# A gated delta rule layer on one core: the root of beta in keys and values, the inverse multiplied from the right, and smaller pieces in the hand-written order

## The chip, the cores and the metric

The kernel runs on one core of a Trainium2 chip, in one launch. The metric is the device time in microseconds. A core has five engines that run their own instruction streams and wait for each other by semaphores: PE (TensorE, the matmuls), DVE (VectorE), ACT (ScalarE), POOL (GpSimd) and SP, which here only issues DMAs. All arithmetic is in float32.

## What is computed

The input has 2 sequences of 2048 rows with 256 columns. The first layer is a delta rule attention with 4 heads of 64 columns, in chunks; the second part is two layers of windowed attention with a gated feed-forward block. Cut to what matters, the first layer is

```python
q, k, v = (silu(silu(short_conv(x @ W))) for each of Wq, Wk, Wv)     # 4 taps
q, k = l2norm(q), l2norm(k)
beta = sigmoid(x @ Wb)
v, k_beta = v * beta, k * beta
attn = inverse of (1 + strict_lower(k_beta @ k.T))                    # per chunk
u, w = attn @ v, attn @ k_beta
for each chunk:
    u_adj = u - w @ S
    o = q @ S + lower(q @ k.T) @ u_adj
    S = S + k.T @ u_adj
o = mix of o and an exponential moving average of v; rms norm; @ Wo; + x; layer norm
```

## The kernel before

The delta rule layer works with chunks of 128 rows: 16 chunks of each of the two sequences. A **pair** `w` is chunk `w` of both sequences; `b` is the sequence, `g = w % 2` picks one of two sets of buffers. The work of a pair is cut into four stages, each a generator that yields after a **piece**:

- `projections` (P): the rows are transposed (L363), multiplied with the weights (L371, L379, L384), and ACT brings them to SBUF with the first tap applied (L708 to L716).
- `averages` and `products` (F, the front): DVE adds the other taps (L552), the activation and the moving average (L579). Then the gates are transposed (L397) and DVE makes beta and the mixing factors from them (L593 to L596). Queries, keys and values are transposed to rows, POOL raises the sums of squares to a power (L849), DVE scales queries and keys (L609), POOL multiplies the keys by beta into `kb` (L853). PE transposes `kb`, queries and keys (L355), ACT copies them to `tT` (L761, L764), and PE forms for each head the products `k kb^T` and `k q^T` (L423). The first goes to `LT` (ACT, L772), the second, masked, to `PT` (DVE, L618). POOL builds from `LT` the first step of the inverse, on 2 x 2 blocks (L876, L881, two instructions each).
- `doublings` (D): PE transposes `LT` (L435), ACT cuts six lower parts `L` out of it (L780). Six levels then double the blocks that are inverted. A level is, for each sequence: transpose and product on PE (L448, L450), a copy `T` on ACT (L787), a masked copy `G` on DVE (L626), a product on PE (L458), a subtraction on DVE (L633), and a copy of the other half on POOL (L896).
- `end` (E): `r = v beta - kb S` (L467, L641), `u = inverse r` (L476, L794), the output `q S + P u` (L483, L486), the addition `k^T u` to the state (L492, L651), the norms and the output projection (L504, L670, L679). SP stores the rows (L976).

In step `w` the engines do P of pair `w + 2`, F of pair `w + 1`, D of pair `w` and E of pair `w - 1`. The order of the pieces on each engine is written out by hand, one letter for a piece:

```python
ORDER_PE = "DEDEEDDDPPDPDEPPDDEPDDEPDDFDDEDDFDEEDDEDFDDFDFDDF"
ORDER_DVE = "EFEDFDDFFFFDDFDDEFDEDEDFDEDFDEDDFFDEDFDDDEDDFEDDF"
for whose in order.replace(" ", ""):
    next(pieces[whose], None)
```

An engine executes its pieces in that order, so a piece that waits holds back all that stand behind it. Before the step of the last pair POOL also prepares tables of the second part (`fill`, L918 to L943). The second part (lines from L1176 on) begins when the layer has ended; the change leaves it as it is.

## Time and profile before

| | |
|---|---|
| median of 3 runs (lowest, highest) | 2309.82 us (2308.35, 2310.03) |
| the profiled execution, its own time | 2308.79 us |
| its span, first to last instruction | 2307.0 us |
| PE busy over the span | 2096.2 us (91%) |
| DVE busy | 1693.8 us (73%) |
| ACT busy | 1263.8 us (55%) |
| POOL busy | 1222.3 us (53%) |

The span is the time from the first to the last instruction; the own time of the execution has 1.8 us more around it. "Busy" counts the time in which an engine executes an instruction. A share over the whole span mixes the two parts of the kernel, so the rows below are taken from the first part, and most of them from seven full steps of it.

### The profile page before, as it was taken

The page shows a single profiled execution, that of the slowest core. Times are in us where ns is not written, and L with a number is a line of the kernel's source. Part 1 is how long each engine was busy: PE and PEld are TensorE (multiplying, and loading weights), DVE is VectorE, ACT ScalarE, POOL GpSimd, SP SyncE. Part 2 cuts the span into 40 slices and gives each one's busy share as a digit, 9 for nine tenths or more (in the row PEclk, how much of TensorE's full clock was granted, in tenths as well). Part 3 has the DMA queues.
Part 4 walks back from the last instruction along what each step waited for, and adds up shares of the span by engine and source line. Part 5 has one row for each costly group of instructions (what it writes and reads, how often), then busy time and mean ns, then how long its engine had stood idle before and what let it go on. Part 6 is the DMA issues. An engine that isn't in the chain of part 4 may idle for free.

```text
span 2307.0 us, 59821 instructions
## 1 busy us (share of the span) xinstructions
PE 2096.2 (91%) x18784; PEld 1689.4 (73%) x18784; DVE 1693.8 (73%) x5146; ACT 1263.8 (55%) x3342; POOL 1222.3 (53%) x1810
## 2 busy tenths in 40 slices
PE   4799899899887599999999999999999999999997
PEld 3688888888876377777777777777767777777775
DVE  3698898898985367676767676767777777777774
ACT  3565565565543255555656555556555555555552
POOL 1555645645645345455555545555566565655552
PEclk9999999999999799999999999999999999999999
DMA  3000000000003200000000000000000000000000
GB/s 101 1 6 6 10 5 6 10 5 6 10 6 126 84 2 1 0 0 0 0 0 0 0 0 0 0 1 11 10 14 9 14 9 14 9 9 14 9 14 10
DMA packets 33478, 30.64 MB, mean 13 GB/s; under 512 B 10382, under 2 KB 32228, under 8 KB 33380
## 3 DMA queue, kind: packets, MB, share of 16 engines
q1 hardware_dynamic: 33380, 29.32, 4.0%
q8 instruction: 64, 1.05, 0.2%
q14 instruction: 34, 0.28, 0.0%
HBM read 20.92 MB, written 8.39 MB: 13 GB/s over the span
## 4 chain that ended last, share of the span: by engine, by line
PE 49%; ACT 5%; issue 5%; DVE 4%; POOL 2%; DVEq 1%; ACTq 0%; POOLq 0%
PE f_H L1305 12%; PE f_H L1317 8%; PE f_F L1186 6%; PE f_F L1187 6%; ACT L1595 3%; PE f_O L1248 3%; PE f_T L1234 3%; PE f_O L1262 3%; PE f_F L1196 2%; PE f_S L1221 2%; ACT f_E L1595 2%; PE f_H L1308 1%; PE f_H L1292 1%; POOL f_rstd L1720 1%; DVE f_E L1417 1%
## 5 line engine op out<-in xcount | busy, mean ns | idle before, releaser
L1403 DVE CUSTOM_DVE_ANT_0 f_masked<-r_mask,f_S 128x192 f32<-128x192 f32 x512 | 154.8, 349 | 151.7 <-PE f_S L1221 151.7
L1595 ACT ACTIVATE f_E<-f_masked,f_nmax 128x192 f32<-128x192 f32 x512 | 227.9, 446 | 25.4 <-DVE f_nmax L1403 17.8
L1417 DVE TENSOR_SCALAR f_E<-f_E,f_rsum 128x192 f32<-128x192 f32 x512 | 213.0, 457 | 9.1
L1672 POOL TENSOR_TENSOR f_rn<-f_rf,r_nhalf 128x8 f32<-128x8 f32 x128 | 214.0, 1672 | 10.7
L1711 POOL COPY f_V<-f_V 128x512 f32<-128x512 f32 x64 | 39.3, 615 | 299.2 <-PE f_O L1262 299.2
L1678 POOL TENSOR_TENSOR f_rot<-f_rc,f_rs 128x512 f32<-128x512 f32 x128 | 162.9, 1273 | 50.9 <-DVE f_rs L1389 50.9
L1424 DVE COPY f_ET<-f_T 128x384 f32<-128x384 f32 x256 | 140.7, 550 | 56.4 <-PE f_T L1234 53.4
L1305 PEld LDWEIGHTS f_H<-f_zT,f_w 128*128 128x128 f32 x1280 | 156.6, 194 | 33.2 <-DVE f_zT L1463 16.1
L1305 PEld LDWEIGHTS f_H<-f_zT,r_w 128*128 128x128 f32 x1280 | 154.9, 192 | 30.8 <-issue 15.3
L1554 ACT ACTIVATE f_sq<-f_F 128x512 f32<-128x512 f32 x128 | 76.5, 597 | 175.0 <-PE f_F L1187 175.0
L552 DVE SCALAR_TENSOR_TENSOR a_conv<-a_pre,a_cw,a_conv 128x256 f32<-128x256 f32 x288 | 150.6, 580 | 17.6 <-ACT a_prem L700 17.6
L1305 PE MATMUL f_H<-f_zT,f_w 128*128 128x128 f32 x1280 | 157.9, 279 | 3.1 <-DVE f_zT L1463 1.6
L1305 PE MATMUL f_H<-f_zT,r_w 128*128 128x128 f32 x1280 | 155.3, 276 | 0.0
L1234 PE MATMUL f_T<-r_ident,f_E 128*128 128x128 f32 x768 | 130.1, 279 | 26.4 <-DVE f_E L1417 25.5
L1234 PEld LDWEIGHTS f_T<-r_ident,f_E 128*128 128x128 f32 x768 | 91.3, 141 | 80.2 <-DVE f_E L1417 66.5
L1685 POOL TENSOR_TENSOR f_qk<-f_rot,f_rn 128x512 f32<-128x512 f32 x128 | 141.3, 1104 | 5.0
L458 PE MATMUL a_Q<-a_G,a_T 128*128 128x128 f32 x768 | 121.4, 285 | 22.1 <-DVE a_G L626 21.2
L1603 ACT ACTIVATE f_oT<-f_O 128x512 f32<-128x512 f32 x64 | 38.2, 597 | 176.7 <-PE f_O L1262 176.7
L1617 ACT ACTIVATE f_gel<-f_H,r_bias 128x128 f32<-128x128 f32 x320 | 96.7, 368 | 65.4 <-PE f_H L1305 64.7
L1473 DVE SCALAR_TENSOR_TENSOR r_uT<-f_H,r_bias,f_gel 128x128 f32<-128x128 f32 x320 | 93.8, 343 | 51.2 <-ACT f_gel L1617 42.6
L458 PEld LDWEIGHTS a_Q<-a_G,a_T 128*128 128x128 f32 x768 | 101.4, 193 | 36.9 <-issue 33.8
L1221 PE MATMUL f_S<-f_kT,f_qT 64*64 64x192 f32 (+2 forms) x3072 | 117.0, 279 | 4.5 <-DVE f_nmax L1403 1.6
(236 smaller groups left out, 6073.4 us busy)
## 6 DMA issues: line engine op xcount, KB each, us to landing
x_norm<-r_X SPq DMA_DIRECT2D x32, 128.0 KB, 1.7
f_xn<-x_norm SPq DMA_DIRECT2D x32, 128.0 KB, 2.1
out_dram<-f_y SPq DMA_DIRECT2D x32, 128.0 KB, 1.7
r_X<-in_x_dram SPq DMA_DIRECT2D x2, 1792.0 KB, 11.5
r_rope<-in_rope_dram SPq DMA_DIRECT2D x1, 2048.0 KB
r_wqkv<-in_wqkv_dram SPq DMA_DIRECT2D x1, 1536.0 KB
f_wqkv<-in_wqkv_dram SPq DMA_DIRECT2D x1, 1536.0 KB
r_w<-in_w_dram SPq DMA_DIRECT2D x1, 1364.0 KB
```

The lines of the kernel that those rows point to most:

```text
L458: mm = pe.matmul(Q[b][:, f * P:(f + 1) * P], T[b][:, f, :], G[b][:, f, :], start=True, stop=True)
L552: dve.scalar_tensor_tensor(out=acc, in0=src, scalar=weight, in1=acc, op0=ALU.mult, op1=ALU.add)\
L1221: mm = pe.matmul(S[e][half * HW:(half + 1) * HW, j * BAND + at:j * BAND + at + size], qT[rows, c, half * HW:(half + 1) * HW], kT[b][rows, ...
L1234: mm = pe.transpose(T[:, i * W:(i + 1) * W], shares[:, i * W:(i + 1) * W], ident[:])
L1305: mm = pe.matmul(bank[:, i * W:(i + 1) * W], w1[l][:, k, cols], zT[:, k, :], start=(k == 0), stop=(k == 1))
L1317: mm = pe.matmul(H0[:, 0:D], uT[0:rows_of(c), c, :], w2[l][0:rows_of(c), c, :], start=(c == 0), stop=(c == NU - 1))
L1403: low = dve.tensor_tensor_reduce(masked[g % 2][:, j, :], mask[:, window, j, :], S[j][:, (g % 2) * BAND:(g % 2 + 1) * BAND], 1.0, 3e38, ALU ...
L1417: share = dve.tensor_scalar(E[g % 2][:, j, :], E[g % 2][:, j, :], rsum[:, h:h + 1], None, ALU.mult)
L1595: e = act.activation(E[g % 2][:, j, :], masked[g % 2][:, j, :], ACT.Exp, scale=-1.0, bias=nmax[:, h:h + 1], accum_out=psum_e[:, h:h + 1])
L1672: pool.tensor_tensor(rn[:, part, :], rf[:, part, :], nhalf[:, 0:FH], ALU.pow).then_inc(rn_ready.sem, 1)
L1678: pool.tensor_tensor(rot[:, part, :], rc[:, part, :], rs[:, part, :], ALU.add).then_inc(rot_summed.sem, 1)
L1685: pool.tensor_tensor(qk[:, part, :].rearrange("p (h d) -> p h d", h=FH), rot[:, part, :].rearrange("p (h d) -> p h d", h=FH), along(rn[:, ...
```

## The change

- **The root of beta in keys and values.** Keys and values carry the square root of beta each, so `k kb^T` becomes `k' k'^T`, a symmetric matrix. POOL makes the root after both sequences' gates: a floor, a power 1/2, a half of it (three instructions of 8 columns), and multiplies the key part of the norms by it (one of 4 columns per sequence). `kb` on POOL, the second transposition of the keys (into FC), its copy L764, the transposition of `LT` (L435) with its bank of products, and one of four small gate instructions per sequence on DVE are gone. The lower parts `L` are cut out of `KK` in SBUF, one level at a time.
- **The share of the average on ACT.** `em` is made by ACT in one go, by four instructions of 64 columns with the mixing factor as scale, in place of a copy on ACT and a product on POOL.
- **The first step of the inverse** goes to a buffer `S0` of its own, of which only the odd columns change: two POOL instructions per sequence in place of four. The even columns are set once ahead of the loop.
- **Column halves.** The inverse times `r`, the masked products times `u` and the products for the state are cut into two matmuls each whose stationary operand has 64 columns and whose results lie on partitions 0 to 63 and 64 to 127. Of the state's products only the 64 x 64 blocks on the diagonal are formed.
- **Finer pieces and other orders.** Projections, averages, the output and the small norms yield more often, and all four orders are written anew.

The core of the diff:

```diff
-        ORDER_PE = "DEDEEDDDPPDPDEPPDDEPDDEPDDFDDEDDFDEEDDEDFDDFDFDDF"
+        ORDER_PE = "EDEDEPPDEPPPDEEPDDEEPPDPPDDPDFDEDDDEEDDFDFDDEDDFFDFDD"
...
         def buffer(g, b, i):
-            return Sx[b] if i % 2 else R[g][b]
+            return S0[b] if i == 0 else Sx[b] if i % 2 else R[g][b]
...
+        def column_halves(at):
+
+            return [(slice(i * DA, (i + 1) * DA), slice(at + i * DA, at + (i + 1) * DA)) for i in range(2)]
...
-                    pe.wait_ge(*kb_ready(w, b))
+                    pe.wait_ge(*qk_ready(w, b))
                     turn(FA, fam_full, bank_for_products(fam_read, fa_read, w, 1 + b),
-                         [x for f in range(2) for x in (kb[b][:, f * P:(f + 1) * P], qk[g][b][:, f * P:(f + 1) * P])])
-                    turn(FC, fcm_full, bank_for_products(fcm_read, fc_read, w, 3 + b),
-                         [qk[g][b][:, (2 + f) * P:(3 + f) * P] for f in range(2)])
-                    yield
...
-                for b in range(B):
-                    pe.wait_ge(*lt_ready(w, b, 1))
-                    pe.wait_ge(*R_ready(w - 1, b, NLEV - 1))
-                    for h in range(AH):
-                        mm = pe.transpose(Q[b][:, h * P:(h + 1) * P], LT[b][:, h, :], ident[:])
-                    mm.then_inc(q_full.sems[b], 1)
-                    yield
...
+                        pe.wait_ge(*L_ready(w, b, i))
...
-                        mm = pe.matmul(Z2[:, h * DA:(h + 1) * DA], R[g][b][:, h * P:(h + 1) * P], r[b][:, h, :], start=True, stop=True)
+                        for rows, at in column_halves(h * P):
+                            mm = pe.matmul(Z2[rows, h * DA:(h + 1) * DA], R[g][b][:, at], r[b][:, h, :], start=True, stop=True)
...
+                    for h in range(AH):
+                        for rows, at in column_halves(0):
+                            mm = pe.matmul(Z1[rows, h * DA:(h + 1) * DA], PT[g][b][:, h, at], u[b][:, h, :], start=False, stop=True,
...
+                        for e, (rows, at) in enumerate(column_halves(D + f * P)):
+                            mm = pe.matmul(Z2[rows, f * DA:(f + 1) * DA], qk[g][b][:, at], u[b][:, 2 * f + e, :], start=True, stop=True)
...
-                    dve.wait_ge(*beta_ready(w, b, 1))
+                    dve.wait_ge(*rooth_ready(w))
                     dve.tensor_tensor(vb[g][b][:].rearrange("p (h d) -> p h d", h=AH), FB[:, 0:D].rearrange("p (h d) -> p h d", h=AH),
-                                      along(beta[b][:, 1, :], DA), ALU.mult).then_inc(vb_ready.sems[b], 1)
+                                      along(rooth[:, b, :], DA), ALU.mult).then_inc(vb_ready.sems[b], 1)
...
+                    for h in range(AH):
+                        at = slice(h * DA, (h + 1) * DA)
+                        share = act.activation(em[g][b][:, at], FB[:, D + h * DA:D + (h + 1) * DA], ACT.Copy,
+                                               scale=mixs[g][b][:, 0, h:h + 1])
...
             def products(w, g):
                 for b in range(B):
+                    pool.wait_ge(*beta_ready(w, b))
+                pool.sem_inc(passed_pool, 1)
+                pool.tensor_scalar(floor[:], beta[:], 1e-30, None, ALU.max).then_inc(floor_ready.sem, 1)
+                pool.wait_ge(*floor_ready(w))
+                pool.tensor_tensor(root[:].rearrange("p b h -> p (b h)"), floor[:].rearrange("p b h -> p (b h)"), half[:], ALU.pow)\
+                    .then_inc(root_ready.sem, 1)
+                pool.wait_ge(*root_ready(w))
+                pool.sem_inc(passed_pool, 1)
+                pool.tensor_scalar(rooth[:], root[:], 0.5, None, ALU.mult).then_inc(rooth_ready.sem, 1)
+                yield
...
+                    pool.tensor_tensor(odd_columns(S0[b]), KK[b][:].rearrange("p h (c d x) -> p d h c x", d=2, x=2)[:, :, :, :, 1],
+                                       odd_of(tables[:, NLEV, :]), ALU.mult).then_inc(m1_ready.sems[b], 1)
                     pool.wait_ge(*m1_ready(w, b))
+                    pool.tensor_tensor(odd_columns(S0[b]), odd_of(ident[:]), odd_columns(S0[b]), ALU.subtract)\
+                        .then_inc(R0_ready.sems[b], 1)
```

PE at the turn from one step to the next, before. The rows run from the products of the second sequence (L423) over the transposition of `LT` (L435) and `kb S` (L467) to the inverse times `r` (L476) and the first level (L448, L450):

```order
L423 MATMUL a_FB<-a_tT 128x256 x2
L423 MATMUL a_FC<-a_tT 128x256 x2
L435 MATMUL a_Q<-r_ident,a_LT 128x128 x4
L467 MATMUL a_Z<-a_St,a_tT 128x128 x2
L435 MATMUL a_Q<-r_ident,a_LT 128x128 x4
L467 MATMUL a_Z<-a_St,a_tT 128x128 x2
L476 MATMUL a_Z<-a_r,a_R 128x64 x4
L448 MATMUL a_Q<-r_ident,a_R 128x128 x2
L450 MATMUL a_Q<-a_R,a_L 128x128 x2
```

The same turn in the changed kernel, where L444, L482, L492, L463 and L465 are the former L423, L467, L476, L448 and L450, and L473 is the last level's second product (formerly L458):

```order
L444 MATMUL a_FB<-a_tT 128x256 x2
L444 MATMUL a_FC<-a_tT 128x256 x2
L473 MATMUL a_Q<-a_G,a_T 128x128 x4
L482 MATMUL a_Z<-a_St,a_tT 128x128 x2
L463 MATMUL a_Q<-r_ident,a_S 128x128 x2
L465 MATMUL a_Q<-a_S,a_L 128x128 x2
L482 MATMUL a_Z<-a_St,a_tT 128x128 x2
L463 MATMUL a_Q<-r_ident,a_S 128x128 x2
L465 MATMUL a_Q<-a_S,a_L 128x128 x2
L492 MATMUL a_Z<-a_r,a_R 64x64 x8
```

The eight transpositions have gone, the last level's second products now stand behind the products of the front, and the first level stands ahead of the inverse times `r`.

DVE from the last gates to the first instruction that scales the values, before (L593 to L596 make the gates' factors, L633 is a level's subtraction, L665 the output's norm, L600 the sum of squares, L604 the values):

```order
L593 TENSOR_SCALAR a_beta<-a_FC 128x4
L594 TENSOR_SCALAR a_beta<-a_FC 128x4
L595 TENSOR_SCALAR a_mixs<-a_FC 128x4
L596 TENSOR_SCALAR a_mixs<-a_FC 128x4
L633 TENSOR_TENSOR a_Sx<-a_R,a_Q 128x32x8
L665 TENSOR_TENSOR a_o<-a_o,a_ro 128x256
L633 TENSOR_TENSOR a_Sx<-a_R,a_Q 128x32x8
L600 TENSOR_REDUCE a_ss<-a_sqa 128x8
L604 TENSOR_TENSOR a_vb<-a_FB,a_beta 128x256
```

The same place in the changed kernel (L613 to L615, L645 for the masked copy `G`, L654, L686, L619, L623):

```order
L613 TENSOR_SCALAR a_beta<-a_FC 128x4
L614 TENSOR_SCALAR a_mixs<-a_FC 128x4
L615 TENSOR_SCALAR a_mixs<-a_FC 128x4
L645 TENSOR_TENSOR a_G<-a_Q,a_tables 128x256
L686 TENSOR_TENSOR a_o<-a_o,a_ro 128x256
L645 TENSOR_TENSOR a_G<-a_Q,a_tables 128x256
L654 TENSOR_TENSOR a_Sx<-a_R,a_Q 128x32x8
L686 TENSOR_TENSOR a_o<-a_o,a_ro 128x256
L654 TENSOR_TENSOR a_Sx<-a_R,a_Q 128x32x8
L619 TENSOR_REDUCE a_ss<-a_sqa 128x8
L623 TENSOR_TENSOR a_vb<-a_FB,a_rooth 128x256
```

Seven instructions stand between the last gate and the values where four stood, and the values now read what POOL makes from the gates (L881, L883, L887) instead of what DVE made itself.

## Rows read from the trace of the kernel before

**Rows 1.** Seven full steps, busy time by engine: one step, and the sum of seven.
```profile
305.60:348.30 42.70, 38.91 (x321) 36.24 (x320) 38.66 (x97) 25.01 (x73) 25.11 (x42) 1.00 0.02 7
sum 299.70, PE 272.59 PEld 253.68 DVE 270.51 ACT 175.09 POOL 168.77; mean PE 38.94 PEld 36.24 DVE 38.64 ACT 25.01 POOL 24.11
```

**Rows 2.** Timeline: second gate of first and last pair, start of the second part.
```profile
51.30 0.45 PE L397 MATMUL a_FC<-r_ident,a_gate 128*128 128x128 f32 x1 [0.51 <-DVE a_mixs L596]
692.66 0.30 PE L397 MATMUL a_FC<-r_ident,a_gate 128*128 128x128 f32 x1 [0.51 <-issue]
771.65 0.10 POOL L1745 MEMSET f_yT<- 128x1 f32 x1 [2.40 <-issue]
```

**Rows 3.** DVE's waits in seven steps: us in total, times, longest.
```profile
DVE a_Sx L633 <- PE a_Q L458: 6.7, 14, 0.6
DVE a_G L626 <- ACT a_T L787: 6.5, 7, 0.9
DVE a_PT L618 <- ACT a_LT L772: 3.3, 7, 0.5
```

**Rows 4.** PE's timeline in one step: start, us, instructions, idle before.
```profile
301.56 0.39 PE L483 MATMUL a_Z<-a_St,a_tT 128*128 128x128 f32 x2
...
303.35 0.61 PE L384 MATMUL a_FC<-a_xT,a_wgate 128*128 128x128 f32 x4
...
323.29 0.63 PE L435 MATMUL a_Q<-r_ident,a_LT 128*128 128x128 f32 x4 [0.77 <-DVE a_R L633]
323.75 0.61 PE L467 MATMUL a_Z<-a_St,a_tT 128*128 128x128 f32 x4
...
325.49 1.00 PE L476 MATMUL a_Z<-a_r,a_R 128*128 128x64 f32 x8
326.33 0.39 PE L448 MATMUL a_Q<-r_ident,a_R 128*128 128x128 f32 x2
```

**Rows 5.** PE's timeline in the second part, into and out of column halves (128*64).
```profile
1299.78 0.38 PE L1317 MATMUL f_H<-r_w,r_uT 43*128 43x256 f32 x1
1300.08 1.15 PE L1248 MATMUL f_O<-f_ET,f_V 128*64 128x64 f32 x32
1301.16 0.27 PE L1262 MATMUL f_O<-f_ET,f_V 64*64 64x64 f32 x1
```

**Rows 6.** DVE's taps and POOL beside them, timeline of the same step.
```profile
324.78 3.25 DVE L552 SCALAR_TENSOR_TENSOR a_conv<-a_pre,a_cw,a_conv 128x256 f32<-128x256 f32 x4
...
331.25 2.45 DVE L552 SCALAR_TENSOR_TENSOR a_conv<-a_pre,a_cw,a_conv 128x256 f32<-128x256 f32 x6
...
324.15 1.84 POOL L876 TENSOR_TENSOR a_R<-a_LT,a_tables 128x256 f32<-128x256 f32 x2
...
331.51 2.47 POOL L896 COPY a_R<-a_Sx 128x256 f32<-128x256 f32 x1 [1.12 <-DVE a_Sx L633]
```

**Rows 7.** Instruction groups in seven steps, by form: count, busy us, mean ns, idle before.
```profile
L552 DVE SCALAR_TENSOR_TENSOR a_conv<-a_pre,a_cw,a_conv 128x256 f32<-128x256 f32 x126 | 66.7, 586 | 0.0
L626 DVE TENSOR_TENSOR a_G<-a_Q,a_tables 128x256 f32<-128x256 f32 x84 | 34.3, 415 | 7.0 <-ACT a_T L787 6.5
...
L876 POOL TENSOR_TENSOR a_R<-a_LT,a_tables 128x256 f32<-128x256 f32 x28 | 24.1, 884 | 4.1 <-ACT a_LT L772 4.1
L849 POOL TENSOR_TENSOR a_rn<-a_se,r_nhalf 128x8 f32<-128x8 f32 x14 | 23.3, 1663 | 1.2
L881 POOL TENSOR_TENSOR a_R<-r_ident,a_R 128x256 f32<-128x256 f32 x28 | 21.9, 802 | 1.1
L853 POOL TENSOR_TENSOR a_kb<-a_qk,a_beta 128x256 f32<-128x256 f32 x14 | 8.6, 615 | 1.6 <-DVE a_qk L609 1.6
L860 POOL TENSOR_TENSOR a_em<-a_emat,a_mixs 128x256 f32<-128x256 f32 x14 | 8.3, 615 | 0.0
L847 POOL TENSOR_SCALAR a_se<-a_ss 128x8 f32<-128x8 f32 x14 | 3.5, 251 | 12.0 <-DVE a_ss L600 12.0
```

**Rows 8.** PE's timeline in the step of the last pair.
```profile
724.48 0.66 PE L448 MATMUL a_Q<-r_ident,a_Sx 128*128 128x128 f32 x2 [8.19 <-POOL a_Sx L896]
```

More of the change, by code:

```diff
@@ L171, in delta_layer @@
         xw = each("xw", [P, D], fb)
-        beta = each("beta", [P, 2, AH], fb)
+        half = fb("half", [P, B * AH])
+        beta = fb("beta", [P, B, AH])
+        floor = fb("floor", [P, B, AH])
+        root = fb("root", [P, B, AH])
+        rooth = fb("rooth", [P, B, AH])
         mixs = by_pair("mixs", [P, 2, AH])
@@ L179, in delta_layer @@
         vb = by_pair("vb", [P, D])
[L180 to L182 removed]
+        tT = by_pair("tT", [P, 2, 2, P])
         PT = by_pair("PT", [P, AH, P])
[L184 removed]
+        KK = each("KK", [P, AH, P])
         L = each("L", [P, NLEV, 2, P])
@@ L187, in delta_layer @@
         Sx = each("Sx", [P, AH * P])
+        S0 = each("S0", [P, AH * P])
         T = each("T", [P, 2, P])
@@ L724, in projections @@
                 yield
-                projected(w, g, 0)
+                yield from projected(w, g, 0)
                 yield
@@ L728, in projections @@
                 yield
-                projected(w, g, 1)
+                yield from projected(w, g, 1)
                 yield
@@ L774, in products, with lower @@
                     yield
             def doublings(w, g):
[L777 to L783 removed]
+                def lower(i):
+                    for b in range(B):
+                        if i == 0:
+                            act.wait_ge(*kk_ready(w, b, 1))
+                        act.wait_ge(*q_full(w - 1, b, 2 * i))
+                        act.activation(L[b][:, i].rearrange("p f (c x) -> p (f c) x", x=2 ** (i + 1)),
+                                       KK[b][:].rearrange("p h k -> p (h k)").rearrange("p (c d x) -> p d c x", d=2, x=2 ** (i + 1))[:, 0],
+                                       ACT.Copy).then_inc(L_ready.sems[b], 1)
+                        yield
@@ L813, in _ @@
                 pool.memset(tile, 0.0).then_inc(zeroed, 1)
+            pool.memset(half[:], 0.5).then_inc(zeroed, 1)
+            for b in range(B):
+                for side in range(2):
+                    pool.tensor_copy(in_order(S0[b], side), ordered(ident[:], side)).then_inc(zeroed, 1)
             pool.wait_ge(weights, 16 * N_WEIGHTS)
@@ L844, in products @@
                 for b in range(B):
+                    pool.wait_ge(*beta_ready(w, b))
[7 more added lines that the diff above has]
+                pool.tensor_scalar(rooth[:], root[:], 0.5, None, ALU.mult).then_inc(rooth_ready.sem, 1)
+                yield
+                for b in range(B):
                     pool.wait_ge(*ss_ready(w, b))
@@ L879, in products @@
                     pool.wait_ge(*m1_ready(w, b))
-                    for side in range(2):
-                        first = pool.tensor_tensor(in_order(side), ordered(ident[:], side), in_order(side), ALU.subtract)
-                    first.then_inc(R0_ready.sems[b], 1)
+                    pool.tensor_tensor(odd_columns(S0[b]), odd_of(ident[:]), odd_columns(S0[b]), ALU.subtract)\
+                        .then_inc(R0_ready.sems[b], 1)
                     yield
```

153 lines of the change are left out of this document (70 added, 83 removed).

## The prediction

> **What bounds the kernel now.** I read the time of the two parts first, then a full step, then the waits in it. The second part of the program starts at 771.65 us of the span [rows 2], and the change does not touch it, so its 1535 us stay. The first part runs in steps: from the second gate of the first pair at 51.30 to that of the last at 692.66 [rows 2] there are 15 steps in 641.4 us, 42.8 us each. Ahead of it lie 51 us of start, behind it 79 us in which the pipeline runs empty.
>
> In a full step DVE is busy 38.64 us and PE 38.94, of 42.8 [rows 1]; ACT (25.0) and POOL (24.1) are far from it. PE's busy time contains the tails of matmuls that nothing follows, so the two are about equal, and the order ties them: DVE waits for PE (a level's second product) 6.7 us in seven steps, for the copies `T` that follow PE's first products 6.5, for the copies of `LT` 3.3 [rows 3]. In all DVE stands still 42.81 - 38.64 = 4.2 us a step [rows 1]. The reader is to see two things: neither engine is full, and DVE is the one with little to lose, because the change takes much from PE and POOL and nearly nothing from DVE.
>
> **DVE is also slowed while it works.** Six taps take 2.45 us, 0.41 each, but the four at the step's start take 3.25, 0.81 each, and there POOL is at the first step of the inverse [rows 6]. Over seven steps 126 taps take 66.7 us [rows 7], 9.5 a step; eighteen at 0.41 would take 7.4. So POOL's neighbourhood costs DVE 2.1 us a step in the taps alone. POOL pays too: one of its copies took 2.47 us beside taps [rows 6].
>
> **The change, part by part, per step.**
>
> *PE, transpositions.* Eight of `LT` and four of the keys go. Four hold PE from 323.29 to 323.75 [rows 4], 0.115 each: 12 x 0.115 = 1.4 us less. Also gone is the wait of 0.77 us ahead of them for the bank [rows 4]; it is not added here, since the first level, which now needs that bank, inherits it.
>
> *PE, column halves.* The inverse times `r` holds PE from 325.49 to 326.33, 0.84 us for 8 records; output and state from 301.56 to 303.35, 1.79 us [rows 4]. In the second part 32 records of the same form (128 rows, 64 columns) run from 1300.08 to 1301.16, 0.034 each with what it takes to leave the form; entering it takes at most the 0.30 us from the record ahead [rows 5]. I take half, 0.15, since part of the 0.30 is that record itself. Then the first becomes 16 x 0.034 + 0.15 = 0.69, the second 4 x 0.115 + 24 x 0.034 + 0.15 = 1.43: 0.51 less for a sequence, 1.0 a step (0.4 with an entry of 0.30, 1.6 with none). The Trainium skill, TensorEngine Tiling (Array Packing), Key Properties, speaks against such pieces: a change of the tiling mode drains the engine. The trace agrees, the record ahead keeps its place for 0.30 us. Without the rule PE would get 3.0 us back, with it 2.4.
>
> So PE loses 1.4 + 1.0 = 2.4 us of work a step. It is hidden work as far as DVE is the later one; its worth is in DVE's waits, below.
>
> *POOL.* The first step of the inverse goes from 4 x 0.884 + 4 x 0.802 = 6.7 us to half of it; `kb` and `em` go (4 x 0.615 = 2.5). Added are the root (one power, at most 1.66 as for the norms of 8 columns), a floor and a half of 0.25 each, and two products, bounded by 0.25 and 0.615 each: 2.7 to 3.4 [rows 7]. POOL does about 2.8 us less. POOL is not the bound, but the half of the inverse's first step that goes, 3.4 us, is what lay beside the first taps. Of DVE's 2.1 us I give back half, 1.1, as that POOL work halves while the copies of rows and borders stay there. The ends are 0, if other POOL work moves into its place, and 2.1.
>
> *ACT.* `em` takes four instructions where one stood, the two `k` copies go: +4 instructions a step at the mean of 25.01 / 73 = 0.34 us [rows 1], 1.4 us, in 17.7 us of idle time. If that cover failed, `T` would come late and DVE's `G` with it, one wait of up to 1.4. The six parts `L` of each sequence no longer stand in one block ahead of the first `T`, which favours the first level.
>
> *DVE.* Two small gate instructions go; I count nothing. What is moved matters more: the values now read the halved root. After the last gate POOL needs 0.25 + 1.66 + 0.25 = 2.2 us [rows 7], and the handoffs. DVE has seven instructions to do in between, six of 0.41 as L626 [rows 7] and a longer one, 2.9 us or a little under where they overlap. So I price this new wait at nothing, with a thin cover. The norm of the keys has a further product of 0.25 or so behind its power; the scaled queries wait that much longer, but the path past them is shorter by `kb` (0.615).
>
> *DVE's waits, 4.2 us a step.* PE is 2.4 us lighter, the path from the products to the first level has lost the transposition, and no sequence waits behind twelve `L` copies. But the waits for copies of the products (now `KK`, 3.3 us in seven steps) and for the second products of a level, which need `G` and `T` just ahead of them, are latencies and not load; finer pieces fill some. I take 1.0 off. The ends: nothing, if each engine waits in other places as long as now, and 2.4, what PE has lost.
>
> *The sum.* 1.1 + 1.0 = 2.1 us off a step, 42.8 to 40.7; over 15 steps 31.5. The last pair's step has PE standing for 8.19 us behind POOL [rows 8], which prepares the second part's tables after the first step of the inverse; POOL gets there earlier by up to 3.4 us, of which I take 2. At the start the root is exposed once and `kb` and the transpositions are gone: nothing. 2308.8 (the profiled execution's own time) - 31.5 - 2 = 2275.3. The median of the runs lies 1.0 above the profiled execution, so I say 2276.
>
> **The rivals.**
>
> *1. Nothing much comes of it.* The two halves of the sum fail together: DVE stays slowed, because other POOL instructions take the place of those removed beside its taps, and its waits move but do not shrink. For it: DVE has as many instructions as before, and POOL's copies of the levels are as many. Against it: the half of the inverse's first step was the longest POOL stretch there. The time: 0 to 0.4 us a step and 0 to 2 at the end, 2302 to 2310. Chance 0.13; measurement tells 0.2% (4.6 us) from no change, so half of it is a faster kernel and half the same.
>
> *2. Slower: the root holds the values.* If POOL comes to the floor late (it has a copy of a level ahead of it, and such a copy took 2.47 us beside taps [rows 6]), `vb` waits, and in DVE's order all levels, the norms and the next transpositions queue behind it, PE behind these. The cover is 2.9 against 2.2 and handoffs, some 0.5 us. It decides from the point where the root comes over 2.6 us late (0.5 of cover, 2.1 of gain). A copy of 2.47 and another of 0.9 would do: 0.8 us more a step, 15 x 0.8 = 12, 2322. Against it: the taps are long over when the gates come. Chance 0.08.
>
> *3. Much more.* DVE gets back all 2.1 us of slowing and 1.5 of waits: 3.6 us a step, 54 us, and 3 at the end, 2252. DVE would then be busy 36.5 of 39.2, which is 93%. The Trainium skill, SBUF — State Buffer, Who interferes with whom, says that a VectorE instruction with two SBUF inputs and a GpSimd instruction that reads SBUF take turns at a shared pair of ports, the later one blocked in full; by that rule each us less of POOL's work beside taps would give up to one us back. The doubled taps [rows 6] agree with it in kind. Chance 0.12.
>
> **How the numbers follow.** The forecast itself has 0.67. Its own range, with waits and slowing each half as good or half as bad again, is 2260 to 2291. Faster: 0.67 + 0.12 + 0.07 = 0.86; same 0.06; slower 0.08. The range leaves out 0.08 of rival 2, half of rival 1 and half of rival 3, 0.2 in all: 2254 to 2303.
>
> **What would show it.** In the profile after: a step of about 40.7 us between the gates, and the second part as long as before. DVE busy near 37.5 us a step and still the fullest engine, PE's busy time down to some 36. The first four taps well under 3.25 us; the mean tap near 0.52. Records of 64 columns near 0.034 us apart, and a gap of up to 0.30 where they start. DVE's waits for PE's second products smaller, none of weight ahead of `vb`. The prediction is wrong if DVE waits for the root, if the taps are as slow as now with a shorter POOL beside them, or if PE's lighter load shows up only as idle time of PE with a step of 42.8 us.

## The result, and the profile after

| | before | after |
|---|---|---|
| median (lowest, highest) of 4 runs each, taken together | 2309.93 us (2308.35, 2312.90) | 2278.61 us (2277.92, 2278.94) |
| ratio after to before, 95% interval | | 0.986 (0.9846 to 0.9875) |
| the profiled execution, its own time; its span | 2308.79; 2307.0 us | 2278.76; 2276.9 us |
| PE, DVE, ACT, POOL busy over the span | 2096.2, 1693.8, 1263.8, 1222.3 us | 2071.2, 1670.9, 1274.2, 1179.9 us |

The change takes 31.3 us off. The marks that divide the time stand in the timeline of the changed kernel: the second gate of the first and of the last pair, and the first instruction of the second part (before: [rows 2]).

```profile
51.58 0.45 PE L421 MATMUL a_FC<-r_ident,a_gate 128*128 128x128 f32 x1 [0.44 <-DVE a_mixs L615]
...
660.78 0.45 PE L421 MATMUL a_FC<-r_ident,a_gate 128*128 128x128 f32 x1 [0.43 <-issue]
...
739.83 0.10 POOL L1773 MEMSET f_yT<- 128x1 f32 x1 [2.40 <-issue]
```

The start is 0.28 us longer, the 15 steps take 609.2 us where 641.4 stood (32.2 less), the tail from the last gate to the second part is 79.05 us where 78.99 stood, and the second part takes 1537.1 us where 1535.3 stood. So all of the gain lies in the steps. The first two steps lose 3.0 us each, those in the middle 2.0. These marks are of one execution each, which are 30.0 us apart; the medians are 31.3 apart.

Seven full steps of the changed kernel, by windows (start and end, us, busy time of the engines, granted clock, DMA share, GB/s); before: [rows 1].

```profile
291.70:332.45 40.75, 37.27 (x346) 33.45 (x346) 37.18 (x94) 25.77 (x78) 21.49 (x39) 1.00 0.02 8
...
sum 285.60, PE 260.62 PEld 234.08 DVE 259.87 ACT 180.04 POOL 150.12; mean PE 37.23 PEld 33.44 DVE 37.12 ACT 25.72 POOL 21.45
```

A step takes 285.60 / 7 = 40.80 us (before 42.81). DVE works 37.12 of them (38.64) and stands still 3.68 (4.17). So 1.5 of the 2.0 us are DVE's own time and 0.5 its waits. Per step, PE lost 1.7 us of busy time, POOL 2.7, ACT gained 0.7.

Where DVE's time went, by groups of the same seven steps (count, busy us, mean ns, idle before):

```profile
L570 DVE SCALAR_TENSOR_TENSOR a_conv<-a_pre,a_cw,a_conv 128x256 f32<-128x256 f32 x126 | 58.1, 517 | 0.0
...
L904 POOL TENSOR_TENSOR a_S<-a_KK,a_tables 128x256 f32<-128x256 f32 x14 | 16.3, 1163 | 1.0 <-ACT a_KK L796 0.6
...
L907 POOL TENSOR_TENSOR a_S<-r_ident,a_S 128x256 f32<-128x256 f32 x14 | 13.8, 984 | 1.1
...
L700 DVE TENSOR_SCALAR r_X<-a_xs,a_mv,a_rstd 128x256 f32 x14 | 13.5, 1004 | 0.0
```

and the scaling of the last norm in the kernel before, where it is L679, by the group and by the timeline of one step with POOL's first step of the inverse beside it:

```profile
L679 DVE TENSOR_SCALAR r_X<-a_xs,a_mv,a_rstd 128x256 f32 x14 | 10.5, 787 | 0.0
...
321.26 1.56 DVE L679 TENSOR_SCALAR r_X<-a_xs,a_mv,a_rstd 128x256 f32 x2
...
320.97 1.69 POOL L876 TENSOR_TENSOR a_R<-a_LT,a_tables 128x256 f32<-128x256 f32 x2 [0.61 <-ACT a_LT L772]
```

The taps fell from 586 to 517 ns, (66.7 - 58.1) / 7 = 1.2 us a step [rows 7]. The taps of the mixing factors (4x256, `a_convm`) fell from 615 to 467 ns, another 0.4 us a step. The scaling went the other way, from 0.79 to 1.00 us each, 0.4 us a step: it stood beside POOL's first step of the inverse before and still does, and loses more there. The timeline of one step of the changed kernel (start, us, instructions):

```profile
295.63 0.25 POOL L887 TENSOR_SCALAR a_rooth<-a_root 128x8 f32<-128x8 f32 x1 [0.20 <-POOL a_root L883]
...
306.10 1.16 POOL L904 TENSOR_TENSOR a_S<-a_KK,a_tables 128x256 f32<-128x256 f32 x1
307.33 0.98 POOL L907 TENSOR_TENSOR a_S<-r_ident,a_S 128x256 f32<-128x256 f32 x1
...
308.69 1.18 POOL L904 TENSOR_TENSOR a_S<-a_KK,a_tables 128x256 f32<-128x256 f32 x1
...
296.18 0.41 DVE L623 TENSOR_TENSOR a_vb<-a_FB,a_rooth 128x256 f32<-128x256 f32 x1
...
306.52 1.95 DVE L700 TENSOR_SCALAR r_X<-a_xs,a_mv,a_rstd 128x256 f32 x2
308.39 0.74 DVE L645 TENSOR_TENSOR a_G<-a_Q,a_tables 128x256 f32<-128x256 f32 x2
...
310.94 2.58 DVE L570 SCALAR_TENSOR_TENSOR a_conv<-a_pre,a_cw,a_conv 128x256 f32<-128x256 f32 x4
```

The first four taps take 2.58 us in place of 3.25 [rows 6]. `G`, with an input in PSUM, takes 0.74 us for two although POOL is at the same work; its mean over the seven steps is 0.41 us each, as before [rows 7]. The half root ends at 295.88 and the values begin at 296.18: the cover of the new wait is 0.30 us.

DVE's waits in the seven steps (us in total, times, longest):

```profile
DVE a_PT L637 <- ACT a_KK L796: 6.9, 7, 1.0
DVE a_beta L613 <- PE a_FC L421: 6.6, 14, 0.5
DVE a_R L654 <- PE a_Q L473: 4.8, 7, 0.7
...
DVE a_Sx L654 <- PE a_Q L473: 1.4, 7, 0.2
```

and, before, the wait for the gates:

```profile
DVE a_beta L593 <- PE a_FC L397: 3.1, 7, 0.4
```

The wait for `T` (6.5) has gone, that for the second products of a level went from 6.7 to 4.8 + 1.4 = 6.2, that for the copies of the products doubled from 3.3 to 6.9 [rows 3], and that for the gates doubled from 3.1 to 6.6.

The column halves on PE's timeline, first the inverse times `r`, then output and state:

```profile
312.41 0.69 PE L492 MATMUL a_Z<-a_r,a_R 128*64 128x64 f32 x16
313.03 0.44 PE L383 MATMUL a_FA<-r_ident,a_xw 128*128 128x128 f32 x2
...
319.55 0.61 PE L499 MATMUL a_Z<-a_St,a_tT 128*128 128x128 f32 x4
320.09 0.69 PE L503 MATMUL a_Z<-a_u,a_PT 128*64 128x64 f32 x16
320.61 0.40 PE L511 MATMUL a_Z<-a_u,a_qk 128*64 128x64 f32 x8
320.94 0.71 PE L408 MATMUL a_FC<-a_xT,a_wgate 128*128 128x128 f32 x4
```

They hold PE for 0.62 us (before 0.84) and 1.39 (before 1.79) [rows 4]: 1.2 us less a step for both sequences.

### The profile page after: what moved, and what is told of

Its sections match the earlier page's. It is cut to its first block, busy times and chain, and to the rows that moved or that the text cites. A ratio compares the mean times of both kernels' runs of the same rounds, so it can differ in the third digit from the quotient of the medians.

```text
span 2276.9 us, 60782 instructions
## 1 busy us (share of the span) xinstructions
PE 2071.2 (91%) x19232; PEld 1649.7 (72%) x19232; DVE 1670.9 (73%) x5114; ACT 1274.2 (56%) x3406; POOL 1179.9 (52%) x1767
## 4 chain that ended last, share of the span: by engine, by line
PE 50%; ACT 5%; issue 5%; DVE 4%; POOL 2%; DVEq 1%; ACTq 0%; POOLq 0%
PE f_H L1333 13%; PE f_H L1345 8%; PE f_F L1214 6%; PE f_F L1215 6%; ACT L1623 3%; PE f_O L1276 3%; PE f_T L1262 3%; PE f_O L1290 3%; PE f_F L1224 2%; PE f_S L1249 2%; ACT f_E L1623 2%; PE f_H L1336 1%; PE f_H L1320 1%; POOL f_rstd L1748 1%; DVE f_E L1445 1%
## 5 line engine op out<-in xcount | busy, mean ns | idle before, releaser
L473 PE MATMUL a_Q<-a_G,a_T 128*128 128x128 f32 x768 | 119.1, 285 | 30.3 <-DVE a_G L645 30.2
L570 DVE SCALAR_TENSOR_TENSOR a_conv<-a_pre,a_cw,a_conv 128x256 f32<-128x256 f32 x288 | 132.4, 516 | 18.1 <-ACT a_prem L721 18.1
L473 PEld LDWEIGHTS a_Q<-a_G,a_T 128*128 128x128 f32 x768 | 100.2, 193 | 47.6 <-issue 41.3
```

The costliest lines, as they stand in the source:

```text
L473: mm = pe.matmul(Q[b][:, f * P:(f + 1) * P], T[b][:, f, :], G[b][:, f, :], start=True, stop=True)
```

## The experiments

Theory: DVE sets the full step, by its busy time and its waits; what POOL takes from it, and what it waits for, counts in full, PE's load only where DVE waits right behind it. Rival: PE's load carries the gain. A step is always DVE's busy time plus its idle time, so that this sum comes out decides nothing; the test is whether work added at a known place shows up in the step. Below, "theory 1" and the others are those of the expectation printed just above.

"Full step" is the mean of the eight steps from the second gate of the 6th pair to that of the 14th in each trace; busy and idle times are of a window of that length which begins 0.9 us earlier. Ratios are to the kernel before, run beside, and so not exactly the quotients of the medians listed.

| kernel | median us | ratio (95%) | full step | DVE busy | DVE idle | PE busy |
|---|---|---|---|---|---|---|
| before | 2309.9 | 1 | 42.83 | 38.65 | 4.18 | 38.95 |
| after | 2278.6 | 0.986 (0.9846 to 0.9875) | 40.82 | 37.13 | 3.69 | 37.23 |
| full_columns | 2287.8 | 0.9888 (0.9873 to 0.9903) | 40.85 | 37.15 | 3.70 | 37.79 |
| pool_beside_taps | 2306.5 | 0.9978 (0.9969 to 0.9988) | 42.88 | 39.18 | 3.70 | 37.57 |
| root_late | 2302.1 | 0.9954 (0.9939 to 0.9969) | 42.13 | 37.07 | 5.06 | 37.61 |
| x_split | 2265.4 | 0.9803 (0.979 to 0.9816) | 39.84 | 36.44 | 3.40 | 37.33 |
| before_halves | 2307.5 | 0.998 (0.9971 to 0.9989) | 42.72 | 38.58 | 4.14 | 38.39 |
| before_first_step | 2306.0 | 0.9969 (0.9958 to 0.998) | 42.56 | 37.56 | 5.00 | 38.89 |
| first_step_full | 2371.1 | 1.0246 (1.0232 to 1.026) | 46.95 | 39.40 | 7.55 | 40.70 |
| pe_load_back | 2297.6 | 0.9947 (0.9934 to 0.9961) | 42.26 | 37.20 | 5.06 | 39.25 |
| gates_later | 2267.9 | 0.981 (0.9796 to 0.9823) | 40.33 | 36.85 | 3.48 | 37.39 |
| all3 | 2255.5 | 0.9752 (0.9739 to 0.9766) | 39.15 | 36.33 | 2.82 | 37.06 |
| refill | 2259.5 | 0.9779 (0.9765 to 0.9792) | 39.55 | 36.47 | 3.08 | 37.43 |
| refill_full_columns | 2270.4 | 0.9812 (0.9799 to 0.9826) | 39.97 | 36.62 | 3.35 | 38.07 |

The mean granted clock was 1.00 in most of these steps. It was 0.96 in three of the eight of pe_load_back and of gates_later and in one of root_late, and 0.89 to 0.93 in all eight of first_step_full; those means contain what the lower clock costs.

**full_columns.** The column halves undone.

```diff
-                        for rows, at in column_halves(h * P):
-                            mm = pe.matmul(Z2[rows, h * DA:(h + 1) * DA], R[g][b][:, at], r[b][:, h, :], start=True, stop=True)
+                        mm = pe.matmul(Z2[:, h * DA:(h + 1) * DA], R[g][b][:, h * P:(h + 1) * P], r[b][:, h, :], start=True, stop=True)
...
```

> The changed kernel with its column halves undone: the inverse times r, the masked products times u and the state's products are 128 columns wide again, all else as changed. PE gets some 1.0 us of work a step back (busy 37.2 to about 38.2 us). Theory 1 (DVE and the chain of waits set the step, PE's load counts only where DVE waits for PE right behind it): the step goes from 40.8 to at most 41.2 us, the time to 2279 to 2285 us. Theory 2 (PE's load is on the path as much as DVE's): the step takes the whole 1.0 us more, 2294 us. Theory 3 (the halves are worth nothing): 2278 to 2279 us.

The full step is 40.85 us, as after (40.82): theory 3 there, and nothing of PE's extra load. The time fits none of the three: the run is 23.8 us under the kernel before, where the change is 31.3 under, so 7.5 us came back. By the marks of its trace that is 1.8 us in the first step, 1.1 in the last, and a tail of 84.25 us (79.05). The tail is no clean measure: over all traces here it lies between 75.7 and 84.8 us, with the granted clock in it, and of the four executions of this run three took 2287.5 to 2288.4 us and one 2280.5.

**pool_beside_taps.** Needless POOL products beside the taps.

```diff
                             .then_inc(C_ready.sems[b], 1)
+                        if i == 0 and b == 1:
+                            for f in range(3):
+                                pool.tensor_tensor(spare[:, f], tables[:, 0:2, :], tables[:, 2:4, :], ALU.mult)
                         yield
```

> The changed kernel with three needless POOL products per step (two table tiles of 128x256 multiplied into a spare tile) in the 8.6 us in which POOL stands idle beside the taps, between the copies of the first and the second level. Nobody waits for them, and they must end before POOL's next copy is due. Theory 1 (what POOL takes from DVE while it works goes into the step): the taps take 0.8 to 1.8 us a step more, the step grows by as much, the time is 2290 to 2306 us. Theory 2 (DVE has room, its waits shrink in turn): the taps slow down but the step grows by less than 0.3 us, 2279 to 2283 us. Theory 3 (only POOL pays in such a meeting): the taps stay at 0.41 us and the time at 2279 us.

Eight steps of the changed kernel and of this run by windows, and the group of the taps in both:

```profile
250.74:577.33 326.59, 297.84 (x2768) 267.54 (x2768) 297.05 (x745) 205.79 (x617) 171.40 (x305) 1.00 0.02 8
260.25:603.26 343.01, 300.57 (x2768) 268.19 (x2768) 313.46 (x744) 206.81 (x617) 188.07 (x329) 1.00 0.02 7
```

```profile
L570 DVE SCALAR_TENSOR_TENSOR a_conv<-a_pre,a_cw,a_conv 128x256 f32<-128x256 f32 x144 | 66.4, 517 | 0.0
L571 DVE SCALAR_TENSOR_TENSOR a_conv<-a_pre,a_cw,a_conv 128x256 f32<-128x256 f32 x144 | 82.8, 631 | 0.0
```

POOL's busy time grew by 188.1 - 171.4 = 16.7 us for 24 products, 0.70 each, the taps by 82.8 - 66.4 = 16.4, or 0.68 per product. DVE is busy 2.05 us a step longer, its waits are the same to 0.01, and the step is 2.05 longer. So a microsecond of such POOL work costs DVE a microsecond, and here each of DVE's is one of the step's: theory 1, though its range (0.8 to 1.8 us a step) was too low. The Trainium skill, SBUF — State Buffer, Who interferes with whom, says that a VectorE instruction with two SBUF inputs and a GpSimd instruction that reads SBUF meet at a shared interface, and one with at most one SBUF input does not outside its faster modes; the taps here (two inputs in SBUF) and `G` above (one in PSUM) agree with both halves. The last norm's scaling reads one tile from SBUF and is slowed too; whether it runs in a faster mode no run here shows.

**root_late.** A second power ahead of the half root.

```diff
+                pool.tensor_tensor(spare[:], floor[:].rearrange("p b h -> p (b h)"), half[:], ALU.pow)
                 pool.tensor_scalar(rooth[:], root[:], 0.5, None, ALU.mult).then_inc(rooth_ready.sem, 1)
```

> The changed kernel with a second, needless power of 8 columns on POOL between the root and its half, 1.7 to 1.8 us. In the trace the half ends 0.30 us before DVE takes up the values, so that is the cover. Theory 1 (the values are held by what exceeds the cover, and levels, norms and PE queue behind): 1.5 us more for the values, of which DVE's wait of 0.7 us for PE that follows takes up half; the step grows by 0.8 to 1.5 us, the time is 2291 to 2301 us, with a wait for the half ahead of the values in the trace. Theory 2 (the pipeline takes it up): under 0.3 us a step, up to 2283 us.

DVE's waits in eight steps now begin with

```profile
DVE a_vb L624 <- POOL a_rooth L889: 11.4, 8, 1.4
```

1.43 us a step, and the step is 1.30 longer: theory 1, with a time (2302.1) 1 us above its range. Rival 2 of the prediction was real in kind; it did not come because POOL was on time by 0.30 us.

**x_split.** The last norm in two pieces, the first ahead of the first `PT`.

```diff
-                yield
+                    yield
...
-        ORDER_DVE = "EFDDEFFFFFDDEFEDDFEDFDFFDEDDEDFDDDDFFDEDDFDEFEDDFDD"
+        ORDER_DVE = "EFDDEFFFFFDDEFEDDFEDFDFFDEDDEDFDDDDFFDEDDFDEEFEDDFDD"
```

> The changed kernel with the last norm's two instructions as two pieces on DVE, the first one ahead of the first masked product PT, where DVE stands 0.96 us waiting for the copy of the products and POOL is mostly idle; the second stays behind PT, beside POOL's first step of the inverse, where the two now take 1.95 us. Theory 1 (DVE's busy time and its waits set the step): the first one fills the wait and takes 0.4 in place of 0.98 us, the step loses 0.9 us, the time is 2262 to 2268 us. Theory 2 (the chain from the products over the copies to the next level sets the step there, DVE gets a wait elsewhere): less than 0.3 us a step, 2274 to 2279 us.

Groups and waits in its eight steps, and the two pieces in one of them:

```profile
L700 DVE TENSOR_SCALAR r_X<-a_xs,a_mv,a_rstd 128x256 f32 x16 | 10.0, 628 | 0.0
...
301.74 0.38 DVE L700 TENSOR_SCALAR r_X<-a_xs,a_mv,a_rstd 128x256 f32 x1
...
303.46 0.87 DVE L700 TENSOR_SCALAR r_X<-a_xs,a_mv,a_rstd 128x256 f32 x1
```

```profile
DVE a_PT L637 <- ACT a_KK L796: 5.5, 8, 0.7
```

The scaling fell from 15.4 to 10.0 us: the piece away from POOL's first step takes 0.38 us, the one beside it 0.87. The wait ahead of `PT` fell from 7.9 to 5.5. DVE's busy time is 0.69 us a step shorter, its waits 0.29, the step 0.98: theory 1.

**before_halves.** The column halves alone, in the kernel before (the three places of the change's diff).

> The kernel before with the column halves alone put in (inverse times r, masked products times u, state), nothing else of the change. Theory 1 (PE's load does not set the full step, as the run with full columns says; it counts only at the ends, where PE runs alone and at half clock): full steps stay at 42.8 us, some 2 us come off the first steps and 4 to 6 us off the tail, 2302 to 2306 us where before takes 2310. Theory 2 (PE's load is on the path of the kernel before, where levels and projections stand in other places): 0.5 to 1.0 us a step less, 2290 to 2300 us.

The full step is 42.72, 0.11 us shorter: theory 1. The ends and the time (2307.5) did not do what it said: the tail (76.9 us for 79.0) and the last step (42.0 for 43.7) are shorter, by less than the 4 to 6 us, and the start (52.5 for 51.3) and the first step (42.4 for 41.1) are longer. So in both kernels the halves take over a half microsecond off PE's busy time and next to nothing off the step.

**before_first_step.** The shorter first step of the inverse alone, in the kernel before.

```diff
-            return Sx[b] if i % 2 else R[g][b]
+            return S0[b] if i == 0 else Sx[b] if i % 2 else R[g][b]
...
+                    pool.wait_ge(*R_ready(w - 1, b, 0))
+                    pool.wait_ge(*C_ready(w - 1, b, 0))
+                    pool.tensor_tensor(odd_columns(S0[b]), LT[b][:].rearrange("p h (c d x) -> p d h c x", d=2, x=2)[:, :, :, :, 1],
+                                       odd_of(tables[:, NLEV, :]), ALU.mult).then_inc(m1_ready.sems[b], 1)
                     pool.wait_ge(*m1_ready(w, b))
+                    pool.tensor_tensor(odd_columns(S0[b]), odd_of(ident[:]), odd_columns(S0[b]), ALU.subtract)\
+                        .then_inc(R0_ready.sems[b], 1)
```

> The kernel before with the first step of the inverse alone as in the change: two POOL instructions per sequence on the odd columns of a buffer of its own, all orders and the rest as before. Theory 1 (this is the source of what DVE gained): the taps fall from 0.589 us to 0.50 to 0.53, DVE's busy time by 1.0 to 1.6 us a step, the step from 42.8 to 41.2 to 41.9 us, the time from 2311 to 2288 to 2298 us (the tail too gets up to 2 us shorter). Theory 2 (without the new order POOL's other work moves beside the taps, or PE and its transpositions hold the turn of the step): under 0.4 us a step, 2304 us or more.

The taps and two of DVE's waits in eight steps of it:

```profile
L565 DVE SCALAR_TENSOR_TENSOR a_conv<-a_pre,a_cw,a_conv 128x256 f32<-128x256 f32 x144 | 64.7, 506 | 0.0
```

```profile
DVE a_G L639 <- ACT a_T L800: 10.3, 16, 0.9
...
DVE a_om L659 <- PE a_Z L499: 3.3, 8, 0.4
```

and the wait for `T` in eight steps of the kernel before, where none for `om` of weight stood:

```profile
DVE a_G L626 <- ACT a_T L787: 7.5, 8, 0.9
```

Neither theory as a whole: DVE's time falls as theory 1 has it (taps 506 ns, 1.1 us a step in all), step and time as theory 2 has them (0.27 us, 2306.0). The 0.8 us between went into waits: DVE stands still 5.00 us where 4.18 stood. For `T` it waits 10.3 us in the eight steps, before 7.5, and for the output's products on PE 3.3; together that is 0.76 us a step. So in the kernel before, shorter work of DVE was not enough to shorten the step. What held it is not shown: that PE's transpositions at the turn of the step did, as theory 2 has it, was not tried by itself.

**first_step_full.** The reverse, in the changed kernel: even columns computed too.

```diff
-                    pool.tensor_tensor(odd_columns(S0[b]), ...
+                    for x in range(2):
+                        mm = pool.tensor_tensor(columns(S0[b], x), ...
...
```

> The changed kernel with the first step of the inverse in four POOL instructions per sequence again, the even columns computed too instead of set once (same values). POOL gets about 4.3 us a step more, the second sequence's part beside the last norm's scaling and the first taps. Theory 1 (the two instructions less are what made DVE faster, and DVE's time is the step): DVE's busy time grows by 1.2 to 2.2 us a step and the step by as much, 2297 to 2312 us. Theory 2 (the new order did it, POOL's other work takes the place): under 0.4 us a step, 2279 to 2285 us.

These four instructions are not those of the kernel before: they work on single columns (1.16 and 0.98 us each in the changed kernel) and not on pairs (0.88 and 0.80 [rows 7]). POOL gets 4.1 us more a step by it, where the change took (24.1 + 21.9 - 16.3 - 13.8) / 7 = 2.3 off its first step. DVE's busy time grows by 2.3 us, just over theory 1's 2.2, but the step by 6.1, which no theory had. Two stretches of one step by windows, and PE's row in the timeline at the start of the first:

```profile
306.90:317.00 10.10, 9.04 (x62) 8.02 (x63) 8.66 (x22) 1.73 (x5) 2.17 (x7) 0.51 0.01 2
317.00:330.40 13.40, 13.25 (x146) 12.51 (x145) 10.05 (x26) 11.92 (x36) 3.09 (x6) 1.00 0.01 1
```

```profile
307.30 0.66 PE L463 MATMUL a_Q<-r_ident,a_S 128*128 128x128 f32 x2 [3.40 <-issue]
```

PE stands 3.4 us for the second sequence's first step, which POOL makes beside taps, and the granted clock is then 0.51, the lower of its two levels (1.2 and 2.4 GHz), for the next 10 us. So this run does not price the two instructions: the new order stands on a short first step.

**pe_load_back.** All that PE lost, given back at its places: full columns, and twelve transpositions done over.

```diff
+                for i in again:
+                    pe.transpose(bank[:, i * P:(i + 1) * P], tiles[i], ident[:])
...
-                        for f in range(2):
+                        for f in (0, 1) * (3 if i == 0 else 1):
                             pe.transpose(Q[b][:, f * P:(f + 1) * P], firsts(S)[:, f * P:(f + 1) * P], ident[:])
...
```

> The changed kernel with all the work that PE lost given back at its places and nothing else undone: full columns, and twelve needless transpositions a step (each key tile a second time into the same columns, the first level's transpositions three times over). By their places in the timeline 1.2 + 1.4 us a step. Theory 1 (PE's load is not what shortened the full step, the removal of waits by the new order and DVE's shorter work are): the step grows by at most 0.4 us from 40.82, and the time stands at 2288 us as with the full columns, up to 2295. Theory 2 (the lighter PE carries the waits that the prediction took off, 1.0 us a step, or more): the step grows by 1.0 to 2.0 us, 2303 to 2318 us.

Five of the eight steps take 41.56 or 41.72 us, three some 43.3, with a mean granted clock of 0.96. One of the ordinary steps:

```profile
213.20:254.90 41.70, 38.63 (x319) 36.09 (x318) 37.55 (x94) 25.86 (x79) 21.62 (x39) 1.00 0.02 7
```

In another ordinary step, from 297.4 us on, and in the long one right behind it PE waits 1.15 us for `G` at the same place. The windows behind that wait, in this order, and PE's row in the long step:

```profile
314.20:317.60 3.40, 3.40 (x31) 3.40 (x32) 3.37 (x10) 0.92 (x3) 3.32 (x6) 1.00 0.11 39
...
355.80:359.30 3.50, 3.50 (x17) 3.50 (x18) 2.24 (x7) 0.76 (x3) 3.42 (x8) 0.51 0.13 42
...
355.75 1.97 PE L475 MATMUL a_Q<-a_G,a_T 128*128 128x128 f32 x8 [1.15 <-DVE a_G L645]
```

The mean step is 1.4 us longer than after, in theory 2's range; the ordinary step is 0.8 us longer, between the theories, and the rest came with the lower clock; the time (2297.6) is between them too. With full columns alone the step grew by 0.03, so the 0.8 belongs to the twelve transpositions, or to both together. Those of the keys stand ahead of the products, whose copies DVE waits for (1.2 us ahead of `PT` where 1.0 stood), those of the first level ahead of the first `T`. So this run does not refute the rival: in the changed order PE's load at these places is worth 0.8 us a step or more.

**gates_later, all3, refill.** Three versions that go on from the changed kernel. The first turns both gates back to back into two column ranges and puts a `G` and an output norm ahead of them on DVE. The second adds the split of x_split and makes the half root directly. The third moves three more pieces on DVE.

```diff
-                    pe.transpose(FC[:, 0:P], gate[g][:, b, :], ident[:]).then_inc(fcm_full.sem, 1)
+                    pe.transpose(FC[:, b * P:(b + 1) * P], gate[g][:, b, :], ident[:]).then_inc(fcm_full.sem, 1)
...
-        ORDER_DVE = "EFDDEFFFFFDDEFEDDFEDFDFFDEDDEDFDDDDFFDEDDFDEFEDDFDD"
+        ORDER_DVE = "EFDDEFFFFFDDEFEDDFEDFDFDEFDDEDFDDDDFFDEDDFDEFEDDFDD"   gates_later
+        ORDER_DVE = "EFDDEFFFFFDDEFEDDFEDFDFDEFDDEDFDDDDFFDEDDFDEEFEDDFDD"  all3
+        ORDER_DVE = "EFDDEFFFFFDDEFEDDFEDFDFDEFDEDDFDDEDDFFDDDFDEEDFEDFDD"  refill
...
-                pool.tensor_scalar(floor[:], beta[:], 1e-30, None, ALU.max).then_inc(floor_ready.sem, 1)
+                pool.tensor_scalar(floor[:], beta[:], 0.25, 1e-30, ALU.mult, ALU.max).then_inc(floor_ready.sem, 1)
```

> The changed kernel with the two gates' transpositions to two ranges of columns of one PSUM bank, back to back, DVE waiting for both, and the first G and the first output norm of that place ahead of the gates on DVE instead of behind them. DVE now waits 0.94 us a step at the gates. Theory 1 (DVE's waits count one to one): the wait shrinks to 0 to 0.3 us, the step loses 0.5 to 0.9 us, 2265 to 2272 us. Theory 2 (the root's cover of 0.30 us is eaten, since two instructions less stand between gates and values): the wait moves to the values, the step loses under 0.3 us, 2274 to 2279 us.

> The changed kernel with the last norm split in two pieces, the gates as in the run before, and the half root made directly (a quarter of beta to the power 1/2), the full root from it behind, which takes some 0.45 us out of the path to the values. Theory 1 (all gains are DVE's and add up): the step loses 0.98 + 0.5 to 0.9 us, 2250 to 2258 us. Theory 2 (PE or the chain of a level becomes the bound once DVE is relieved): DVE gets new waits for PE's products and the time stays at 2260 to 2266 us, as with the split alone.

> The run all3 with three more moves in DVE's order: the first addition of the input (with its statistics) ahead of the third level's two subtractions, the second output norm ahead of the second level's first subtraction, the last level's first G ahead of the first PT; each stands where DVE waits 0.3 to 0.7 us for PE or ACT. Theory 1 (DVE is still the bound): 0.8 to 1.4 us a step less than the 39.15 of all3, 2234 to 2244 us. Theory 2 (PE, busy 37.1 of 39.15 us, and the chains of the levels are the bound now): DVE's waits come back elsewhere, less than 0.4 us a step, 2249 to 2256 us.

In gates_later the waits at the gates (7.5 us in eight steps) are gone, but those for the second products of a level grew from 5.5 and 1.6 to 7.1 and 4.3:

```profile
DVE a_R L655 <- PE a_Q L473: 7.1, 12, 0.7
DVE a_Sx L655 <- PE a_Q L473: 4.3, 8, 0.6
```

The step lost 0.5 us in the mean, theory 1 at its lower end; its five steps without the lower clock (40.0 to 40.25 us) lost 0.7. all3 lost 1.7, and at 2255.5 us is the fastest kernel of the study, 2.5% below before: theory 1, DVE's gains still add. refill is 0.4 us a step slower than all3 and fits neither theory: DVE's busy time per step hardly changed, and a wait stands where none was,

```profile
DVE a_G L646 <- ACT a_T L818: 7.5, 8, 0.9
```

0.94 us a step for a `T`. It looks as if a piece put into a gap made the chain of a level later; that is not shown, and which of the three moves did it was not tried.

**refill_full_columns.** The run before with full columns.

> The run before this one with the column halves undone (PE 1.2 us a step more, by its places in the timeline). Theory 1 (DVE still bounds): the step as in refill within 0.2 us; only the ends grow, by up to 9 us as in the run full_columns. Theory 2 (PE has become the bound): the step grows by 0.6 to 1.2 us, the time by 9 to 18 us and the ends on top.

The step grew by 0.41 us, between the theories: in this order a third of PE's 1.2 us counts, where under the order of the changed kernel 0.03 did.

## Why the prediction came out

The time was right (2278.6 in 2254 to 2303, forecast 2276), and so was the step (40.8 for 40.7). The sum held better than its terms: DVE's own time gave 0.4 us a step more than forecast and its waits 0.5 less, and that these two cancel is luck. That the gain comes out of DVE's slowing and its waits was right.

- **DVE's slowing, 1.1 us a step.** DVE's busy time fell by 1.5. The mechanism was right: pool_beside_taps prices it at one to one. The mean tap came to 0.517 us for 0.52, 1.2 us a step. Missed were the taps of the mixing factors, which gained 0.4 us a step too, and the last norm's scaling, which lost 0.4 beside POOL's first step. That the term goes into the step by itself was wrong for the kernel before: there 1.1 us of DVE's time brought 0.27.
- **DVE's waits, 1.0 us.** Net they fell by 0.5. Counted from before_first_step, which has the short POOL work and the old orders, they fell by 1.3 (5.00 to 3.69), so the rest of the change did more than the term said, and mostly let DVE's gain through. That rest is the new orders, the finer pieces, the shorter path to the first level and PE's transpositions that went; how much is whose was not tried apart. Neither the new orders nor the root of beta was run by itself.
- **PE, 2.4 us lighter.** Right in size by the places (1.2 for the halves, 1.4 for the transpositions). Of its worth, the halves bring 0.0 to 0.1 us a step (full_columns, before_halves), the transpositions some 0.8 in the changed order, more where the lower clock came with them. The text priced PE's load as one; it is the place that counts. PE's busy time came to 37.2, not 36: busy times contain the tails of matmuls, as the first part of the prediction itself said, and the halves alone change them by 0.56 us (full_columns, before_halves) where their places say 1.2.
- **POOL.** 2.7 us less, forecast 2.8, but not by its parts: the half of the first step takes 1.16 + 0.98 = 2.1 us a sequence, not 1.7, since the product on single odd columns takes 1.16 us where one on pairs took 0.88 on average, and the subtraction 0.98 for 0.80 [rows 7]: the first step gave 2.3 us and not 3.4. That the total agrees is luck.
- **ACT.** 0.7 us more, not 1.4, and DVE has no wait for a `T` left.
- **The values' wait for the root.** Nothing, as priced, but with 0.30 us of cover and not 0.5; root_late shows what it costs when the cover is gone.
- **The tail, 2 us less: failed.** The step that failed is that POOL's earlier `fill` shortens the end. PE does resume earlier, 29.5 us after the last gate where it was 31.8 [rows 2, 8]:

```profile
690.31 0.66 PE L463 MATMUL a_Q<-r_ident,a_Sx 128*128 128x128 f32 x2 [5.13 <-issue]
```

The end gives it back, at a lower clock; why the clock is lower there was not tried. Two windows ahead of the second part, after:

```profile
714.00:726.00 12.00, 9.55 (x100) 8.14 (x99) 4.31 (x12) 1.18 (x3) 0.00 (x0) 0.59 0.01 2
726.00:739.80 13.80, 5.13 (x12) 2.96 (x12) 4.49 (x13) 1.18 (x3) 4.23 (x8) 0.54 0.10 23
```

and before:

```profile
748.00:760.00 12.00, 7.57 (x61) 6.95 (x60) 5.79 (x17) 1.60 (x4) 1.78 (x5) 1.00 0.07 23
760.00:771.60 11.60, 5.13 (x12) 2.96 (x12) 3.42 (x10) 0.77 (x2) 2.87 (x6) 0.51 0.10 28
```

- **The second part, unchanged: 1.8 us longer.** Nearly all of it lies behind the same matmul 48 us before the end: from there on 280 matmul records take 48.04 us before and 49.72 after, at a granted clock of 0.89 and 0.86. Over all traces here the second part, the same in each kernel, takes 1535.3 to 1540.0 us, so nothing of the change need be behind it.
- **The rivals.** That nothing comes of it is what each of the two parts does alone in the kernel before (0.1 and 0.3 us a step). That much more comes was not in the change, though more was to be had: all3 got another 1.7 us a step out of DVE's waits and slowing.

## What to carry to other kernels

A microsecond saved on an engine counts only where that engine has no slack; here the shorter POOL work took 1.1 us a step off DVE and 0.27 off the step in the kernel before, while in the changed kernel each microsecond added to DVE came out as a full one. Before an order is written anew, ask which waits will stand where the freed time was; after it, test the bound by adding known work to one engine and reading what the step does. Beside a busy GpSimd, put VectorE's instructions that read PSUM, and its SBUF-only ones elsewhere: moving one scaling away from POOL took it from 0.87 us or more to 0.38.

## What the runs showed of the hardware

- One POOL product of two SBUF tiles (0.70 us) took 0.68 us from VectorE's taps beside it (pool_beside_taps); `G`, with an input in PSUM, kept its 0.41 us beside POOL's products.
- A VectorE scaling from SBUF to SBUF (128 x 256) took 0.38 us away from POOL's first step of the inverse, and 0.87 beside it in x_split.
- A GpSimd product over single odd columns of float32 (128 x 256 elements) took 1.16 us, over pairs of columns 0.88 on average [rows 7]. The Trainium skill, GPSIMD Engine Reference, 7. Performance pitfalls for Q7 kernels, has, for kernels written for these cores, a read whose step is more than 8 bytes cost half as much again per element. The step here is 16 bytes, the instruction an ordinary product, and the runs agree in kind: 1.16 / 0.88 = 1.3 times as long.
- PE standing idle 3.4 us, for a late POOL result, was followed by 10 us at the lower clock in the same step, and every step had such a stretch: 6.1 us a step in first_step_full, of which DVE's own time explains 2.3. A wait so long was not needed for it: in pe_load_back the clock was 0.51 for 3.5 us behind a wait of 1.15 us in one step, and stayed at 1.00 behind the same wait in another.
